# Router scores with the router's columns stationary in four strips, and a 32x32 turn on VectorE

## The edit

Before, each of four matmuls has 128 turned tokens as its stationary tile and the router's eight columns moving; the scores land as 128 tokens by 8, four times. After, the stationary tile is the router's 128x8 in each of the four, and the tokens move, 128 in each matmul: for strip b the tokens b*32 to b*32+31 of each of the four tiles. The result of strip b lies on partitions b*32 to b*32+7, with tokens along the row. VectorE then turns each 32x32 block of the bank, 128x128 in all, in place of the copy of 128x32, into the first columns of `xnT`; after it tokens are on partitions again, and the first eight columns of each 32 are the scores. The ranks and totals go to columns behind the scores.

```diff
+QUAD = 32
...
+    RANKS, TOTALS = (slice(NT * QUAD + i * NT * EXPERTS, NT * QUAD + (i + 1) * NT * EXPERTS) for i in range(2))
...
-        self.logits = K.sb(ctx, f"{tag}_logits", [P, NT, EXPERTS])
+        self.logits = self.xnT[:, 0:NT * QUAD].rearrange("p (n e) -> p n e", n=NT)
...
-        self.then(dve, dve.tensor_copy(self.logits[:, :, :],
-                                       self.bank[:, 0:NT * EXPERTS].rearrange("p (a e) -> p a e", a=NT)), r, 1)
+        self.then(dve, dve.transpose(self.xnT[:, 0:NT * QUAD], self.bank[:, 0:NT * QUAD]), r, 1)
...
-            ins = dve.max(self.best[:, n, :], self.logits[:, n, :])
+            ins = dve.max(self.best[:, n, :], self.logits[:, n, 0:EXPERTS])
...
-            dve.max_index(self.best_id[:, n, :], self.best[:, n, :], self.logits[:, n, :])
+            dve.max_index(self.best_id[:, n, :], self.best[:, n, :], self.logits[:, n, 0:EXPERTS])
...
-        total = self.bank[:, 64:96].rearrange("p (a e) -> p a e", a=NT)
+        total = self.bank[:, self.TOTALS].rearrange("p (a e) -> p a e", a=NT)
...
-        for n in range(NT):
-            ins = pe.matmul(self.bank[:, n * EXPERTS:(n + 1) * EXPERTS], self.xnT[:, n * P:(n + 1) * P],
-                            self.C["w_r"][:, :], start=True, stop=True)
+        by_quad = self.xnT[:, :].rearrange("c (n b t) -> c b n t", n=NT, b=P // QUAD)
+        for b in range(P // QUAD):
+            ins = pe.matmul(self.bank[b * QUAD:b * QUAD + EXPERTS, 0:NT * QUAD], self.C["w_r"][:, :], by_quad[:, b, :, :],
+                            start=True, stop=True)
...
-        pe.matmul(self.bank[:, 32:64], self.C["earlier"][:, :], self.member[:, :, :], start=True, stop=True)
-        pe.matmul(self.bank[:, 64:96], self.C["ones"][:, :], self.member[:, :, :], start=True, stop=True)\
+        pe.matmul(self.bank[:, self.RANKS], self.C["earlier"][:, :], self.member[:, :, :], start=True, stop=True)
+        pe.matmul(self.bank[:, self.TOTALS], self.C["ones"][:, :], self.member[:, :, :], start=True, stop=True)\
```

More of the change, by code:

```diff
@@ L229, in placed @@
         self.then(dve, dve.tensor_tensor(self.place[:, :, :], self.before[:, :, :],
-                                         self.bank[:, 32:64].rearrange("p (a e) -> p a e", a=NT), ALU.add), r, 14)
+                                         self.bank[:, self.RANKS].rearrange("p (a e) -> p a e", a=NT), ALU.add), r, 14)
         for k in range(2):
```

## The program it belongs to

```python
def _L0_ffn_ref(h, Wr, W1, W2):          # h: 8 x 512 tokens x 128, layer-normalised
    g = jax.nn.softmax(h @ Wr, axis=-1)  # Wr: 128 x 8
    top2_w, top2_idx = jax.lax.top_k(g, 2)
    top2_w = top2_w / jnp.sum(top2_w, axis=-1, keepdims=True)
    ...
```

## Where the time went without the edit

| | |
|---|---|
| median of 3 runs | 970.48 us (969.15 to 971.28) |
| span of the profiled execution (no other time is given for it) | 967.1 us |
| TensorE matmul busy | 922.7 us, 95% |
| VectorE busy | 563.7 us, 58% |
| ScalarE busy | 541.8 us, 56% |
| mean granted TensorE clock | 0.994 |
| VectorE idle before it reads scores, first router | 25.0 us in 8 waits |
| VectorE idle before it reads scores, second router | 4.4 us in 3 waits |

### Its profile

How to read it: one execution, slowest core, us unless ns; L and a number is a source line. 1 busy time by engine, 2 the same in 40 slices (tenths; PEclk the granted TensorE clock), 3 DMA queues, 4 the chain that set the end, 5 groups by cost and what they waited for, 6 DMA issues and landing times.

```text
span 967.1 us, 31685 instructions
## 1 busy us (share of the span) xinstructions
PE 922.7 (95%) x11919; PEld 687.5 (71%) x11919; DVE 563.7 (58%) x2000; ACT 541.8 (56%) x1083; POOL 369.1 (38%) x386
## 2 busy tenths in 40 slices
PE   7999999999999989998999999999999999999995
PEld 6446656655679989996554584568457779999994
DVE  5235554454377573233669749777975877786114
ACT  2543253343413556555676685786578485666673
POOL 2300322412323676565132012122532164877773
PEclk9999999999999999999999999999999999999998
DMA  8844134314402332324011120111022712233346
GB/s 233 224 89 89 49 69 107 79 39 105 110 19 62 85 94 73 86 83 140 9 51 41 47 90 1 48 40 64 22 60 79 220 54 66 69 86 91 103 122 225
DMA packets 80308, 82.77 MB, mean 86 GB/s; under 512 B 12207, under 2 KB 63236, under 8 KB 79648
## 3 DMA queue, kind: packets, MB, share of 16 engines
q1 hardware_dynamic: 67056, 60.39, 23.8%
q0 software_dynamic: 10176, 19.04, 6.4%
q10 hardware_dynamic: 2928, 1.31, 0.6%
HBM read 53.96 MB, written 27.64 MB: 84 GB/s over the span
## 4 chain that ended last, share of the span: by engine, by line
PE 28%; DVE 15%; DMA 4%; issue 3%; SPq 2%; ACT 1%; POOL 1%; DVEq 0%; POOLq 0%
PE b_ring L2009 8%; PE b_g L2035 4%; PE b_ring L1479 4%; PE b_ring L1490 4%; PE b_ring L1951 3%; PE b_g L2062 3%; DVE b_kq L2429 2%; DMA b_coef<-gram_compact 2%; PE b_ring L2077 1%; DMA gram_compact<-wide 1%; SPq L1743 1%; DVE b_outT L113 1%; DVE b_coef L2340 1%; DVE late L113 1%; DVE b_prod L2337 1%
## 5 line engine op out<-in xcount | busy, mean ns | idle before, releaser
L2009 PE MATMUL b_ring<-late,b_qkT 128*128 128x512 f32 x256 | 121.1, 610 | 6.7 <-DVE b_kq L2429 6.3
L2429 DVE SCALAR_TENSOR_TENSOR b_kq<-b_exp,b_ring 128x512 f32<-128x512 f32 x128 | 82.7, 683 | 34.3 <-ACT b_exp L2166 32.4
L279 POOL DMA_INDIRECT expert_rows<-f_route_sent,f_route_place_id x64 | 63.4, 990 | 98.3 <-DVE f_route_place_id L235 50.8
L2166 ACT ACTIVATE b_exp<-b_ring 128x512 f32<-128x512 f32 x128 | 73.3, 604 | 32.0 <-PE b_ring L2009 16.9
L2009 PEld LDWEIGHTS b_ring<-late,b_qkT 128*128 128x128 f32 x256 | 45.1, 189 | 64.2 <-issue 38.3
L1137 ACT ACTIVATE phik<-a_ring 128x512 f32<-128x512 f32 x64 | 38.2, 597 | 81.4 <-PE a_ring L969 81.4
L279 POOL DMA_INDIRECT expert_rows<-g_route_sent,g_route_place_id x48 | 53.1, 1107 | 73.9 <-PE b_ring L1951 27.1
L1479 PE MATMUL a_ring<-phik 128*128 128x128 f32 x568 | 75.2, 276 | 3.1 <-issue 2.6
L1479 PE MATMUL b_ring<-b_v,b_kq 128*128 128x128 f32 x568 | 75.4, 276 | 0.8 <-issue 0.6
L1452 POOL DMA_INDIRECT expert_parts<-phiqT,a_rn_wide x59 | 60.0, 1018 | 42.0 <-PE a_ring L1479 16.6
L1490 PE MATMUL b_ring<-wide,b_v 128*128 x568 | 75.4, 276 | 0.3 <-issue 0.2
(11 more groups left out here) (369 smaller groups left out, 1852.5 us busy)
## 6 DMA issues: line engine op xcount, KB each, us to landing
a_rn_wide<-norm_compact SPq DMA_DIRECT2D x28, 512.0 KB, 8.3
wide<-in_L_ffn_W SPq DMA_DIRECT2D x32, 256.0 KB, 6.0
a_rn_wide<-expert_rows SPq DMA_DIRECT2D x71, 65.0 KB, 2.0
b_coef<-gram_compact SPq DMA_DIRECT2D x4, 1024.0 KB, 5.1
late<-expert_rows SPq DMA_DIRECT2D x56, 65.0 KB, 1.8
x<-in_L_attn_a_x SPq DMA_DIRECT2D x8, 256.0 KB, 4.2
early<-expert_parts SPq DMA_DIRECT2D x4, 512.0 KB, 8.3
gram_compact<-wide SPq DMA_DIRECT2D x32, 64.0 KB
```

The costliest lines, as they stand in the source:

```text
L279: pool.indirect_dma_start(self.rows, bass.IndirectOffsetOnAxis(self.place_id[:, k, n:n + 1], 0), self.sent[:, n, k, :], None).then_inc(sel ...
L2009: pe.matmul(ring[n % 4][:, :], w, hT[:, g % 2, half * 512:half * 512 + 512], start=True, stop=True)\
L2166: act.activation(exps[:, n % EXPS, :], ring[n % 4][:, :], ACT.Exp, bias=-1.0).then_inc(S["exp_ready"], 1)
L2429: dve.scalar_tensor_tensor(out=kq[:, p % 2, half:half + FOURS // 2, slot:slot + T * FOUR], in0=exps[:, n % EXPS, :].rearrange("p (a n) -> ...
```

## On the chip

Change in run time: -0.3%.

The new kernel takes 967.28 us (median of 20 runs, 962.87 to 970.58) against 969.65 us (median of 20, 964.95 to 971.87) for the kernel before on the same chip. The ratio is 0.997, 95% interval 0.9956 to 0.9984: faster, by 1.5 to 4.3 us. The profiled execution took 962.93 us, span 960.9 us. It is one of the shortest of the 20, so the distance of the two profiles (967.1 to 960.9) is not the gain.

What follows compares the result with a forecast made beforehand. TensorE was taken to bound the kernel; 16 rounds saving 0.4 to 0.5 us give 6.4 to 8 us, less about a fifth, stated as 6 us; 970.5 - 6.3 = 964.2 us, range 961.5 to 968.6 us.

Steps and rivals of the forecast that it cites:

- TensorE bounds the kernel where the change acts: Both stretches shown: TensorE busy 95% of the span, matmuls without a gap, VectorE waiting 25.0 us in the first router.
- A round of scoring falls from 0.81 to 0.89 us to 0.35 to 0.45 us: Each scoring round on TensorE: strips side by side, priced from four existing 256-column strip matmuls at 0.56 us, save 0.4 to 0.5 us.
- forecast 6.4 to 8 us: All 16 scoring rounds: 0.4 to 0.5 us saved in each, all of it TensorE time.
- The rival that strips with a short stream do not overlap: Scoring rounds: eight records at 0.13 us make 1.05 us, 0.2 us more; kernel about 973.7 us; chance of slower 0.04.
- The turn costs VectorE about 0.3 us, 0.1 us more than the copy, and nothing close on TensorE waits for it: VectorE after each scoring: 128x128 turn about 0.3 us against 0.19 us copy; scores come 0.4 us earlier, so choosing starts no later.
- Some rounds lie where another engine ends the wait, and a fifth of the gain is absorbed: Rounds where ScalarE, VectorE or a gather ends the wait absorb the gain; about a fifth off leaves 6 us.

## Afterwards

### Why the prediction was right in its direction and half wrong in its size

The prediction said 964.2 us, 6.3 us less, with a range of 961.5 to 968.6 us; measured are 967.28 us, inside the range, and a ratio that means 2.9 us less (1.5 to 4.3). **The main cause of the outcome: the new scoring frees 6.5 us of TensorE's time, and only the 3.1 us of the first router, in the attention stage and the first mixture, are found again in the kernel's time. In the memory layer and the second mixture TensorE has 3.4 us less to do and stands idle on average 3 us longer (13.4 and 14.7 us of 345 us in two profiles, 12.0 and 10.2 us before), most of all where it waits for VectorE, which also has the longer turn to make.** With the new form in the first router alone the kernel took 0.9946 of the kernel before (0.9927 to 0.9966), with it in both 0.9971 (0.9951 to 0.999), side by side on one chip. The former had the higher clock (a mean of 0.992 against 0.9897); with the clock taken into account they are 3.6 +- 1.3 and 3.5 +- 1.2 us shorter than the kernel before, and apart by 0.1 +- 1.5 us.

- *TensorE bounds the kernel where the change acts.* This was read from the first router and from a share of 95% over the whole span. It held there: from the first round of the first router to the last it took 237.66 us before and 234.93 us after, the saving in full. Behind 600 us it held only in part: the same seven rounds of the second router took 203.82 and 202.83 us in two profiles of the kernel before, and 202.63 and 204.10 us in two of the new one. A busy TensorE that stops for VectorE every few tens of us is still 95% busy. The table of the kernel before had the sign: VectorE sat waiting for the scores in all eight rounds of the first router (25.0 us), but in only three of the second (4.4 us), so there it was often the late one.
- *A round of scoring falls from 0.81 to 0.89 us to 0.35 to 0.45 us, by the strips already in the kernel.* Right, a little cautious: 0.33 us. Not foreseen were 0.09 us more ahead of the strips. The net of 0.38 to 0.46 us a round, 6.5 us in all, lies at the low end of the forecast 6.4 to 8 us. The rival that strips with a short stream do not overlap, which made 973.7 us, fell: eight records in strips fill 0.41 us, eight of the same length with a 128x128 stationary tile 1.06 us.
- *The turn costs VectorE about 0.3 us, 0.1 us more than the copy, and nothing close on TensorE waits for it.* The size was right (0.32 against 0.19 us); that nothing waits for it was not. With the turn added to the kernel before and nothing else changed, the time rose to 1.0023 (1.0007 to 1.0038), 2.0 +- 1.0 us at equal clock for 5.1 us of VectorE's time. In the rounds of the first router it was free (237.62 us from the first to the last). In the second mixture TensorE's wait for the normalised tokens, ahead of a router round, grew from 0.4 to 1.4 us.
- *Some rounds lie where another engine ends the wait, and a fifth of the gain is absorbed.* That gain would be absorbed was foreseen; its size is the step that failed: about half is. It was a flat guess where the waits of TensorE, stage by stage, were to be read. The sum is also not its own terms: a fifth off 6.4 to 8 us leaves 5.1 to 6.4 us, the text says 6, and 6.3 was taken off. The timeline of the new kernel shows the worst place, where VectorE makes the places of one round and normalises the next, and TensorE stands ready:

```profile
832.47 0.41 PE L251 MATMUL b_r<-g_route_xnT,w_r 128*8 128x128 f32 x8
...
844.13 0.29 DVE L233 TENSOR_TENSOR g_route_picked<-g_route_picked,g_route_place 128x32 f32<-128x32 f32 x2
...
844.46 0.22 DVE L235 TENSOR_REDUCE g_route_place_of<-g_route_picked 128x8 f32<-128x64 f32 x1
...
844.71 0.17 DVE L236 CAST g_route_place_id<-g_route_place_of 128x8 uint32<-128x8 f32 x1
844.79 1.11 DVE L114 TENSOR_SCALAR b_v<-x,g_route_ln_meanvar,g_route_ln_rstd 128x128 f32<-128x128 f32 x4
...
846.05 0.63 PE L244 MATMUL b_r<-ident,b_v 128*128 128x128 f32 x4 [1.24 <-DVE b_v L114]
```

The kernel before, the same place:

```profile
837.75 0.96 PE L249 MATMUL b_r<-w_r,g_route_xnT 128*128 128x8 f32 x8
...
849.68 1.11 DVE L113 TENSOR_SCALAR b_v<-x,g_route_ln_meanvar,g_route_ln_rstd 128x128 f32<-128x128 f32 x4
...
850.94 0.63 PE L243 MATMUL b_r<-ident,b_v 128*128 128x128 f32 x4 [0.41 <-DVE b_v L113]
```

And the kernel before with the turn added on VectorE:

```profile
839.43 0.96 PE L250 MATMUL b_r<-w_r,g_route_xnT 128*128 128x8 f32 x8
...
853.57 0.63 PE L244 MATMUL b_r<-ident,b_v 128*128 128x128 f32 x4 [1.36 <-DVE b_v L113]
```

The first line of each is the start of the scoring one round earlier, the last the turn of the tokens, which VectorE releases; the bracket is TensorE's wait. The kernel before takes 13.19 us from one to the other, of which 0.41 us are waiting, so TensorE itself needs 12.78 us. With the turn added it takes 14.14 us, and TensorE's own part is the same 12.78 us: VectorE is 0.95 us later. The new kernel takes 13.58 us, of which TensorE needs 12.34 us. So here TensorE's saving of 0.44 us buys nothing, and VectorE is 0.39 us later besides: the round gets longer, not shorter. A second profile of each has the same numbers within 0.02 us (13.20 us before, 13.59 us new), and with the new scoring in the first router alone it is again 13.19 us. 0.95 and 0.39 us are three times what one round adds on VectorE (0.32 and 0.13 us), which fits three rounds of it adding up; that was not followed further. A second place is the start of the memory layer's last group, where the wait for VectorE was 1.0 us before and 1.6 us after (2.0 us in a second profile of the new kernel). VectorE collides with GpSimd there in both kernels (last section), and whether it does varies with small shifts in time, so this place is no clean price.

- *Making the old scoring matmuls twice* in every round gives a like picture from the other side: 14.3 us more on TensorE made 11.1 +- 1.4 us, all of the 7.1 us in the first router's rounds, 4.0 +- 1.4 us of the 7.1 us behind them. Taking half of the second half's 3.4 us as kept, and charging VectorE's extra 1.0 us there at most in full, the change should bring 3.1 + 1.7 - 1.0 = 3.8 us; measured are 3.5 +- 1.2 us at equal clock. That half is kept is carried over from added work and is not shown for work taken away.

Ruled out as the main cause is the granted clock. The kernel before has much the same spread of it (0.986 to 0.996 over two sets of runs, the new one 0.984 to 0.996), and executions of the two kernels side by side differed in their means by 0.0006 (0.9897 against 0.9903), worth 0.4 us at 0.7 us for 0.001. Whether the new kernel really gets less clock stays open: the difference is smaller than what the runs scatter by. Open too is how the whole loss divides between VectorE's longer program and TensorE's earlier arrival, which is read above for one place only (0.39 and 0.44 us); the new kernel with a cheaper turn was not tried.

### What to carry to other kernels

Time saved on the busiest engine counts only between two places where it waits for no one. Read the busiest engine's waits stage by stage, and price each stage's share by itself: 3.1 us in one half of this kernel came through, and 3.4 us in the other bought nothing that could be measured (0.1 +- 1.5 us). When a change moves work to another engine, a cheap step on it (0.13 us here) has to be read in the stage where that engine is the late one, not where it sits idle; there it can add up over rounds. A neighbour of the same shape in the same trace is a good price list: four 32-column strips at 256 columns gave the cost of the new ones at 128 within 0.1 us.

### What the runs showed of the hardware that was not expected

- Eight matmul records in four strips, 128 fp32 columns each, hold TensorE for 0.33 us, and eight more add 0.22 us; the old eight, with a 128x128 weight load for eight columns each, held it for 0.81 us, and eight more added 0.89 us.
- The runs of the new kernel spread over 0.8% (962.87 to 970.58 us), and the mean granted clock goes with it, at 0.6 to 0.7 us for 0.001. The clock falls to its lower level, 1.2 GHz, for short pieces near 357, 450 and 785 us, where TensorE has just been waiting, in some executions and not in others: 0.90 and 0.79 in the stretches from 345 and from 440 us of one profile of the new kernel, 1.00 and 1.00 in the other. Near 785 us it fell behind a wait of 2.10 us in one, and stayed at the full clock behind the same wait of 2.07 us in the other. The Trainium skill, TensorE: Matmul & The Clock Gate, Part 1, says that the gate knows two levels, a half and the whole, and follows how busy TensorE has been; the traces agree with the two levels, and the falls lie behind waits, but the two like waits with different outcomes show that a wait alone does not decide.
- Eight normalising instructions of VectorE took 5.00 us in the kernel before and 2.14 us with the new scoring in the first router alone. In the long case GpSimd added a 128x1024 tile (2.36 us, from 685.70 us) while they ran; in the short case that add began (688.79 us) after they were done (686.04 + 2.14 us). Kernel before:

```profile
683.41 5.00 DVE L113 TENSOR_SCALAR b_outT<-b_outT,b_ln_out_meanvar,b_ln_out_rstd 128x128 f32<-128x128 f32 x8
...
685.70 2.36 POOL L1842 TENSOR_TENSOR x<-x,ln_b 128x1024 f32<-128x1024 f32 x1
```

First router alone:

```profile
686.04 2.14 DVE L114 TENSOR_SCALAR b_outT<-b_outT,b_ln_out_meanvar,b_ln_out_rstd 128x128 f32<-128x128 f32 x8
...
688.79 2.37 POOL L1855 TENSOR_TENSOR x<-x,ln_b 128x1024 f32<-128x1024 f32 x1
```

The Trainium skill, SBUF — State Buffer, Who interferes with whom, says that such an instruction of VectorE can take the ports that it shares with GpSimd, and that then whoever comes second is blocked until the first is done. The trace agrees: of the eight instructions in the kernel before one alone was long, 3164 ns against a median of 336 ns, from 684.99 to 688.15 us, just past the end of GpSimd's add. It began while GpSimd was scattering rows, ahead of the add. Duration min, median and max of the eight, kernel before and first router alone:

```profile
L113 DVE TENSOR_SCALAR b_outT<-b_outT,b_ln_out_meanvar,b_ln_out_rstd x8: 328/336/3164, 683.4 to 688.1; 128x128 f32<-128x128 f32 x8
...
L114 DVE TENSOR_SCALAR b_outT<-b_outT,b_ln_out_meanvar,b_ln_out_rstd x8: 335/340/501, 686.0 to 687.8; 128x128 f32<-128x128 f32 x8
```

Both profiles of the kernel before and both of the new kernel have the long instruction; the profiles with the new scoring in the first router alone and with the turn added do not. TensorE waited 1.0 us for VectorE behind it before, and not at all in the short case, so a collision of two other engines bears on what a faster TensorE is worth.
